# Weight-repacking stage: its DMAs moved from the SyncE queue to the GpSimd queue, with other staging buffers and a looser barrier behind it

**Profiler page.** One profiled execution on the slowest core, in us unless ns is written; L12 is line 12 of the kernel. 1 busy time (PEld: TensorE's weight loads), 2 busy tenths in 40 slices (PEclk: granted clock), 3 DMA queues, 4 the chain that ended last, 5 costly groups with the idle time before them and its releaser, 6 DMA issues.

```text
span 9230.2 us, 47578 instructions; the slowest of 8 cores (9157.5 to 9230.2 us)
## 1 busy us (share of the span) xinstructions
PE 2946.8 (32%) x12144; PEld 1451.8 (16%) x12144; DVE 3387.9 (37%) x6255; ACT 1064.6 (12%) x2053; POOL 427.9 (5%) x452
## 2 busy tenths in 40 slices
PE   3545454112567644443132020101202010103464
PEld 1131212100133342222011010100101010001121
DVE  0111011111122213333444756667475666654212
ACT  0111111011100020000101111111211111120000
POOL 0000000000000000000000102111110111100000
PEclk9955555555577756666556565656656565655686
DMA  1010101111011111110210000000000000021112
GB/s 31 29 42 32 40 26 36 32 28 35 28 40 39 39 29 33 38 36 22 94 46 15 13 4 17 5 12 6 12 13 4 17 5 12 1 109 46 59 40 61
DMA packets 184912, 283.16 MB, mean 31 GB/s; under 512 B 76689, under 2 KB 139371, under 8 KB 180229
## 3 DMA queue, kind: packets, MB, share of 16 engines
q1 hardware_dynamic: 179528, 263.35, 9.0%
q0 software_dynamic: 5120, 16.78, 0.6%
HBM read 223.21 MB, written 55.10 MB: 30 GB/s over the span
## 4 chain that ended last, share of the span: by engine, by line
DVE 34%; PE 29%; DMA 15%; issue 11%; ACT 6%; SPq 2%; DVEq 1%; POOL 1%; ACTq 0%; POOLq 0%
PE ps L243 22%; DVE a_xh_f L264 7%; PE ps L246 6%; DVE a_xh_f L260 4%; ACT a_st L272 3%; DMA a_st<-s_logat 3%; DVE a_xh_f L252 3%; SPq L82 2%; DMA s_rows<-t_tiny 2%; DVE a_w_f L252 2%; DVE a_st L264 2%; DMA s_wlo<-a_wr 2%; DVE a_w L249 2%; DVE a_xl_f L264 2%; DVE a_xtm L252 1%
## 5 line engine op out<-in xcount | busy, mean ns | idle before, releaser
L243 PE MATMUL ps<-a_st,c_o1f 128*1 128x256 f32 (+3 forms) x992 | 415.4, 533 | 1232.9 <-ACT a_st L272 1185.9
L264 DVE SCALAR_TENSOR_TENSOR a_xh_f<-a_xh_f 128x1024 f32<-128x1024 f32 x448 | 582.9, 1301 | 49.0 <-DVE a_xh_f L260 3.2
L246 PE MATMUL ps<-c_id,a_xtm 128*128 128x128 f32 (+3 forms) x728 | 274.3, 443 | 753.9 <-DMA s_wlo<-a_wr 316.5
L243 PE MATMUL ps<-a_xtm_b,a_w 128*128 128x258 bf16 x2048 | 293.2, 288 | 619.0 <-DVE a_xtm_b L264 450.1
L243 PE MATMUL ps<-a_xh,a_w 128*128 128x512 bf16 (+2 forms) x1664 | 398.2, 404 | 246.8 <-DMA a_xh<-s_hq 68.0
L246 PE MATMUL ps<-c_id,a_xh_f 128*128 128x128 f32 (+1 forms) x536 | 238.2, 444 | 660.1 <-DVE a_xh_f L252 394.9
L252 DVE TENSOR_TENSOR a_xl<-ps,a_xh 128x256 bf16<-128x256 f32 (+1 forms) x264 | 110.0, 417 | 861.4 <-ACT a_xh L272 861.4
L260 DVE TENSOR_SCALAR a_xh_f<-a_xh_f 128x1024 f32<-128x1024 f32 x448 | 344.8, 770 | 49.8 <-DVE a_xh_f L264 2.8
L252 POOL TENSOR_TENSOR a_xh_f<-a_xl_f,t_bt 128x256 f32<-128x256 f32 x224 | 258.8, 1184 | 2002.3 <-DMA t_bt<-s_rows 1381.1
L243 PE MATMUL ps<-t_bt,a_st 128*128 128x16 f32 x1024 | 228.2, 373 | 323.8 <-ACT a_st L272 323.8
L243 PEld LDWEIGHTS ps<-a_xtm_b,a_w 128*128 128x128 bf16 x2048 | 192.1, 102 | 720.4 <-issue 689.5
(11 more groups left out here) (187 smaller groups left out, 4655.9 us busy)
## 6 DMA issues: line engine op xcount, KB each, us to landing
a_st<-s_logat SPq DMA_DIRECT2D x64, 512.0 KB, 3.9
a_xh_f<-w SPq DMA_DIRECT2D x64, 512.0 KB, 3.8
a_xh_f<-w SPq DMA_DIRECT2D x16, 2048.0 KB, 8.0
a_xtm<-xp SPq DMA_DIRECT2D x48, 512.0 KB, 4.6
s_hq<-a_big_b POOLq DMA_DIRECT2D x64, 256.0 KB, 3.9
a_xh<-s_hq SPq DMA_DIRECT2D x128, 128.0 KB, 2.9
a_st<-s_x SPq DMA_DIRECT2D x64, 129.0 KB, 3.2
a_xtm<-w_in SPq DMA_DIRECT2D x16, 512.0 KB, 3.8
```

The source lines that it names most:

```text
L243: e.matmul(o, l, r, start=s1, stop=s2), after=after)
L246: return P.op(T, lambda e, o=out, i=in_, d=ident: e.transpose(o, i, d), after=after)
L264: e.scalar_tensor_tensor(o, x, s, y, op0=p0, op1=p1), after=after)
```

**Timings so far.**

| what | before |
|---|---|
| time, median of 3 (lowest to highest) | 9213.31 us (9206.39 to 9235.27) |
| the profiled execution: its time / its span | 9231.74 us / 9230.2 us |
| spans of the 8 cores | 9157.5 to 9230.2 us |
| W_in repacking, first to last store issued | 1689.7 to 2135.1 us |
| TensorE waiting there for a store to `s_wlo` | 316.5 us in 112 waits |
| TensorE waiting there for a block of W_in | 96.4 us in 15 waits |
| loads of a W_in block (512 KB, SyncE queue), issue to landing | 3.8 us (median) |
| first W_in load issued / last VectorE operation of the scan ended | 1660.1 us / about 1689.4 us |
| last VectorE operation of the stage ended / first load of the next stage issued | 2254.3 us / 2255.3 us |
| granted TensorE clock in the stage (1690 to 2138 us) | 0.50 |

**Computes.**

```python
def _L0_attn_ref(x, ...):
    residual = x
    xn = (x - mu) / jnp.sqrt(var + 1e-05) * ln_g + ln_b
    xz = xn @ W_in.T + b_in            # W_in: 2048 x 1024
    x_proj, z = jnp.split(xz, 2, axis=-1)
    z = jax.nn.silu(z)
    ...                                # a long decaying scan gives x_mean
    y = x_mean @ W_C.T + D_skip * x_proj
    y = y * z
    y = y @ W_out.T + b_out            # W_out: 1024 x 1024
    return y + residual

x = x + _layernorm(_L0_attn_ref(_layernorm(x), ...))
x = x + _layernorm(_L0_ffn_ref(_layernorm(x), ...))   # quantized two-layer net with a conv
```

**Modification.** All DMAs of the repacking stage (16 + 8 block loads and the 128 stores to `s_wlo`) are issued from the GpSimd queue in place of SyncE's. The block loads land in `a_big` in place of `a_xtm` and have DMA tags of their own; the transposes use PSUM banks 0 and 1 in place of 5 and 6. The list `wk` now starts with three whole copies of the barrier `ph4`, so that the first load waits for all of it, where `wk[-3:]` of the old list held only its last three waits (ScalarE, GpSimd, SyncE). The next stage's token loads wait for `ph4` in place of `ph1`.

```diff
--- before.py
+++ after.py
@@ -615,13 +615,13 @@
     if dbg:
         P.dma(g["c0"], sb_c0.ap(), after=ph4)
 
-    natb = [sb_xtm.ap()[:, 0:1024], sb_xtm.ap()[:, 1024:2048]]
-    wk = list(ph4)
+    natb = [bigf[:, 0:1024], bigf[:, 1024:2048]]
+    wk = [list(ph4), list(ph4), list(ph4)]
     for r in range(16):
         lw = P.dma(natb[r % 2], capd(d_win, r * 128 * D, [[1024, 128], [1, 1024]]),
-                   after=wk[-3:])
+                   after=wk[-3:], eng="gpsimd", tag=f"wnat{r % 2}")
         for k in range(KD):
-            bank = ps[5] if k % 2 == 0 else ps[6]
+            bank = ps[0] if k % 2 == 0 else ps[1]
             tp = tpose(bank.ap()[:, 0:128], natb[r % 2][:, k * 128:(k + 1) * 128],
                        sb_id.ap(), after=[lw] + wk[-2:])
             hi = act(sb_w1.ap()[:, k * 2048 + r * 128: k * 2048 + (r + 1) * 128],
@@ -631,13 +631,13 @@
                       sb_w1.ap()[:, k * 2048 + r * 128: k * 2048 + (r + 1) * 128],
                       ALU.mult, ALU.subtract, after=[hi])
             sp = P.dma(capd(s_wlo, (k * 128) * 2 * D + r * 128, [[2048, 128], [1, 128]]),
-                       wrs, after=[lo])
+                       wrs, after=[lo], eng="gpsimd")
             wk.append(sp)
     for r in range(KD):
         lw = P.dma(natb[r % 2], capd(d_wout, r * 128 * D, [[1024, 128], [1, 1024]]),
-                   after=wk[-3:])
+                   after=wk[-3:], eng="gpsimd", tag=f"wnat{r % 2}")
         for k in range(KD):
-            bank = ps[5] if k % 2 == 0 else ps[6]
+            bank = ps[0] if k % 2 == 0 else ps[1]
             tp = tpose(bank.ap()[:, 128:256], natb[r % 2][:, k * 128:(k + 1) * 128],
                        sb_id.ap(), after=[lw] + wk[-2:])
             hi = act(sb_w2.ap()[:, k * 1024 + r * 128: k * 1024 + (r + 1) * 128],
@@ -649,7 +649,7 @@
             wk.append(lo)
     ph1 = P.bar()
 
-    rp2 = range_pipeline(d_xo, 0, TLOC, ph1)
+    rp2 = range_pipeline(d_xo, 0, TLOC, ph4)
     rc2a = row_to_cols(R_SX, 0, 17, 0, rp2)
     rc2 = [rc2a, row_to_cols(R_SQ, 0, 17, 20, rp2 + [rc2a])]
     lc2 = ln_cols(17, rc2)
```

**Forecast.** The prediction took the repacking stage as one serial chain paying every DMA's latency: stores 179 us, loads 24, start 6, less 8 at the seam, about +200 us; going a little below, it forecast 9395 us, between 9310 and 9450.

**Outcome.** The kernel now needs 1.1% more time.

| what | before | after |
|---|---|---|
| time, median of 10 (lowest to highest), same chips | 9224.89 us (9203.74 to 9260.44) | 9331.06 us (9310.29 to 9338.88) |
| ratio, 95% interval | 1 | 1.0112 (1.0098 to 1.0127) |
| the profiled execution: its time / its span | 9231.74 / 9230.2 us | 9319.24 / 9317.7 us |
| W_in part, first to last low part, median of the 8 cores | 445.1 us | 552.5 us |

The kernel is 106 us slower, 1.1%, which is clear of the noise (by the interval, 90 to 117 us). Where the granted clock of one die is a little lower in an execution, as on cores 0 to 3 before (0.606 to 0.607, against 0.610 on cores 4 to 7), its cores take longer (in the median 9219.3 us against 9178.9), so the 87.5 us between the two profiled executions are a rougher figure than the medians.

The account below looks back on a forecast made before the run.

Parts of the forecast that it names:

- The chain is serial and every store's latency counts in full: W_in tiles: each next transpose waits until the store has landed, so store latency counts 128 times, block-load latency 24 times.
- The loss comes from the queue, not from buffers, banks or barriers: Repacking stage: the chain stays and its DMAs change queue, an estimated 1.4 us more per DMA.
- A store starts later on the GpSimd queue, 0.54 against 0.07 us: Gap from VectorE's end to the store's start: 0.54 us on GpSimd against some 0.07 us on SyncE.
- A store then flies 0.9 us longer, so 1.4 us per DMA and 179 us in all: The 128 W_in stores: 256 KB transfers land in 3.9 us on GpSimd, 3.0 on SyncE; with later start, 179 us.
- The loads cost 1.0 us each, 24 us: The 24 block loads, each waiting for the block before it: 1.0 us more each, 24 us in all.
- Start +6 us, seam -8 us: First load waits for the scan's end, some 6 us; next stage's tokens load earlier, saving about 8 us.
- part of the 0.9 us may belong to the size: Store flight: the extra 0.9 us, seen at 256 KB, may partly shrink with size, so the forecast goes below +200 us.

**Why the prediction was right, and which term was too large.**

Main cause: the weights are repacked tile by tile in a serial chain, in which each of 128 transposes waits until the store of the tile before has landed (the first of a block through the block's load, which waits for that store). A store from the GpSimd queue takes 0.75 us more from the end of the low part to the next transpose (2.42 us against 1.66), and the stage paid this 128 times, some 95 us. With the 15 block loads between them the W_in part grew from 445.1 to 552.5 us, 107 us, where the measured loss is 106 us (1.1%, interval 1.0 to 1.3%); the W_out part, the start and the seam (+5.8, +8.2 and -9.1 us) nearly cancel.

- *The chain is serial and every store's latency counts in full.* Right. With a transpose of the changed kernel waiting only for the store of two tiles before, a pair of tiles took 3.77 us where one took 3.79 us, and the queue's price in the W_in part fell from 107 to 60 us. If the work of the queue had been the limit, neither would have moved.
- *The loss comes from the queue, not from buffers, banks or barriers.* Right. The queue alone changed gave a ratio of 1.0122 (1.0088 to 1.0155); all the rest alone gave 0.998 (0.996 to 1.0); the changed kernel with only its 128 small stores back on SyncE gave 1.0009 (0.9989 to 1.003).
- *A store starts later on the GpSimd queue, 0.54 against 0.07 us.* Right: 0.53 us behind VectorE in the changed stage, so 0.46 us more per store, about three fifths of its price.
- *A store then flies 0.9 us longer, so 1.4 us per DMA and 179 us in all.* This is the step that failed, by its size. The flight (from the start of the store's record to its landing) grew by 0.29 us (1.75 against 1.46), the sum per store by 0.75, the 128 stores by about 95 us. Of the 0.29 us, 0.22 us are the longer record of the store on the GpSimd queue (0.54 against 0.32 us). The 0.9 us came from setting the median of the 256 KB stores of the feed-forward stage (3.9 us) against a load of the same size (3.0 us). That median is of stores issued in bursts: within one burst it rises from 2.9 to 4.6 us, as each queues behind those before it. One that went alone took 2.7 us, and 2.3 us when it was moved to SyncE. The price of the flight there is 0.4 us. Both sides of the comparison were wrong, the one a burst, the other a transfer in the other direction.
- *The loads cost 1.0 us each, 24 us.* A little high. With only the loads on the GpSimd queue the W_in part was 10 to 12 us longer for the 15 loads that lie in it, about 0.75 us each; the 8 of W_out added 5.8 us in the changed kernel. Together some 18 us.
- *Start +6 us, seam -8 us.* Near: +8.2 us and -9.1 us. The seam is the work of the new buffers and the looser barrier alone: with all DMAs left on SyncE the token loads were issued only behind the last weight load, 14 us before the stage ended, and VectorE still went on after 0.24 us. Of the start some 5.4 us come with the first load's wait for the whole scan (in the same run the first low part began 5.5 us behind the scan's end); the other 2.8 us came with the GpSimd queue, beside two token loads that then run at the same time, and which of the two costs them is not shown.

The forecast of 9395 us was 64 us too high. The term of the stores was 84 us too large and that of the loads 6 us; part of it was taken back by a forecast 19 us under its own sum, and by the median of before, which came out 12 us higher over ten runs than over the first three. That the range held the result is in part luck. The prediction says that part of the 0.9 us may belong to the size, but works out no lower bound: 9310 us is 97 us above its median of before, and the measured 9331 us lies in the lowest sixth of the range. By its own terms without any extra flight (128 x 0.47 for the stores, 24 for the loads, 6 less 8) it would have come to 82 us.

The Trainium skill, page "DMA: Bandwidth & Descriptors", section "Latency and other measured facts", gives about 0.6 us to the first byte for DMAs whose descriptors hardware writes (SyncE, ScalarE) and about 1 us for those of GpSimd. The 0.4 us between them are near what the flights here show (0.29 us at 32 KB, 0.4 us at 256 KB). An estimate by these two figures alone would be 0.4 us more per store; measured were 0.75 us, of which 0.46 us pass before the store's record starts.

**What to carry to other kernels.**

In a chain where each step waits for its own DMA, moving the DMA to another queue changes only its latency, and the price is the difference times the number of steps; here 0.75 us from the end of the producer to the start of the waiter, of which the flight was the smaller part. Read it from a DMA that goes alone and in the same direction, by both gaps (producer's end to start, start to the waiter), not from a median over a burst. The chain itself was worth more than the choice of queue: a second store in flight, on the queue of before (with the new buffers and the looser barrier), made the kernel 1.8% faster than it was before the change.

**What the runs showed of the hardware.**

- On this chip a DMA from the GpSimd queue began 0.53 us after the VectorE operation that it waited for, against 0.07 us on SyncE. The record of a GpSimd DMA is of 0.54 us for 128 rows (32 KB and 512 KB alike) and 0.75 us for the 256 KB store with four pieces in each of 128 rows; on SyncE these DMAs have records of 0.32 us (32 KB), 0.33 us (512 KB) and 0.36 us (256 KB).
- The flight on the GpSimd queue was longer by 0.29 us (32 KB store), 0.4 us (256 KB store alone) and 0.3 us (512 KB load of W_out, 4.0 against 3.7 us), the record by 0.22, 0.39 and 0.20 us. So most of the longer flight is the longer record; that it is its cause is argued from these three pairs and was not tested.
- Two small stores in flight on either queue overlap almost wholly: on the GpSimd queue their records stand 0.54 us apart, and a pair took 3.77 us where one took 3.79; on SyncE a pair took 3.03 us where one took 3.04.
- Seven 256 KB stores issued back to back, one every 0.75 us, landed 2.9 to 4.6 us after their issue. The last was issued 6 x 0.75 = 4.5 us behind the first and landed 1.7 us later in its own flight, so they landed about (4.5 + 1.7) / 6 = 1.0 us apart: the transfer is slower than the issue. From 8125 to 8128 us the queue's packets took 95 to 99% of the time of the 16 DMA engines.
- A long wait of a queue for one thing can take the place of its waits for others: 64 stores moved to the SyncE queue made it wait 1335 us for their data, while all its waits together grew by 3 us (8680.5 to 8683.2 us on core 5).
